# TensorE's order of fills: the transposes, first queries and first keys of layer 1 ahead of the last three fills of layer 0, with new orders on all engines

**Trace summary.** One profiled execution on the slowest core, in us unless ns is written; L12 is line 12 of the kernel. 1 busy time (PEld: TensorE's weight loads), 2 busy tenths in 40 slices (PEclk: granted clock), 3 DMA queues, 4 the chain that ended last, 5 costly groups with the idle time before them and its releaser, 6 DMA issues.

```text
span 1964.3 us, 50135 instructions
## 1 busy us (share of the span) xinstructions
PE 1904.5 (97%) x17612; PEld 1291.2 (66%) x17612; DVE 1747.0 (89%) x4163; ACT 1608.9 (82%) x3022; POOL 1321.3 (67%) x1723
## 2 busy tenths in 40 slices
PE   8999999999999999999999999999999999999797
PEld 4566666766666666666766666676666666666566
DVE  4457999999999999999999999999999999999987
ACT  4447898888879888897988889888888988889877
POOL 4275666867667586666858666685766758666776
PEclk9899999999999999999999999999999999999889
DMA  6116999998999999999999999999999999999987
GB/s 198 60 39 137 182 199 196 182 194 179 201 200 186 191 188 189 190 193 204 178 197 179 194 190 191 203 187 184 187 196 196 195 189 186 182 183 189 196 187 146
DMA packets 917531, 355.67 MB, mean 181 GB/s; under 512 B 798624, under 2 KB 892576, under 8 KB 917280
## 3 DMA queue, kind: packets, MB, share of 16 engines
q1 hardware_dynamic: 917280, 352.47, 90.8%
HBM read 119.54 MB, written 37.75 MB: 80 GB/s over the span
## 4 chain that ended last, share of the span: by engine, by line
PE 56%; DVE 17%; ACT 14%; issue 9%; POOL 3%; DMA 2%; SPq 0%; DVEq 0%; ACTq 0%; POOLq 0%
PE work L746 30%; PE scores L879 5%; PE work L817 5%; PE work L819 4%; DVE scores L1252 4%; PE work L818 4%; DVE p_split L1263 3%; PE heads_out L914 3%; ACT p_split L1068 2%; ACT scores L1049 2%; DVE erow L1173 2%; DVE hw_lo L1135 2%; ACT nat L998 2%; ACT work L1021 2%; PE heads_out L916 2%
## 5 line engine op out<-in xcount | busy, mean ns | idle before, releaser
L1252 DVE CUSTOM_DVE_ANT_0 scores<-scores,bias 128x512 f32<-128x512 f32 x768 | 523.2, 694 | 21.8 <-PE scores L879 20.8
L1049 ACT ACTIVATE scores<-scores,neg_max 128x512 f32<-128x512 f32 x708 | 470.5, 671 | 67.0 <-DVE neg_max L1252 66.8
L1263 DVE SCALAR_TENSOR_TENSOR p_split<-scores,p_split 128x512 f16<-128x512 f32 x708 | 477.9, 682 | 35.8 <-ACT p_split L1068 33.6
L1068 ACT ACTIVATE p_split<-scores 128x512 f16<-128x512 f32 x708 | 422.4, 608 | 6.6 <-DMA pT<-p_split 1.1
L879 PE MATMUL scores<-k_stack,q_stack 96*128 96x512 f16 x768 | 276.0, 385 | 11.9 <-DVE p_split L1263 4.6
L914 PE MATMUL heads_out<-v_sb,pT 128*128 128x66 f16 x2976 | 247.9, 192 | 6.1 <-DMA pT<-p_split 3.6
L914 PEld LDWEIGHTS heads_out<-v_sb,pT 128*128 128x128 f16 x2976 | 211.8, 98 | 44.8 <-issue 8.7
L916 PE MATMUL heads_out<-v_sb,pT 128*128 128x34 f16 x2976 | 238.8, 179 | 0.0
L916 PEld LDWEIGHTS heads_out<-v_sb,pT 128*128 128x128 f16 x2976 | 192.3, 97 | 50.7 <-issue 1.3
L817 PE MATMUL work<-hl_hi,e_hi 128*128 128x386 f32 x512 | 194.6, 380 | 4.5 <-POOL e_lo L1397 2.7
L1407 POOL TENSOR_TENSOR erow<-erow,adjT_sb 128x512 f32<-128x512 f32 x128 | 165.5, 1293 | 35.2 <-ACT erow L979 35.2
(11 more groups left out here) (148 smaller groups left out, 6011.3 us busy)
## 6 DMA issues: line engine op xcount, KB each, us to landing
qk_dram<-qk_split SPq DMA_DIRECT2D x96, 256.0 KB, 3.0
q_stack<-qk_dram SPq DMA_DIRECT2D x144, 128.0 KB, 3.1
k_stack<-qk_dram SPq DMA_DIRECT2D x144, 128.0 KB, 3.6
adjT_sb<-in_adjT SPq DMA_DIRECT2D x64, 256.0 KB, 3.1
bias<-in_adj SPq DMA_DIRECT2D x64, 256.0 KB, 3.3
xT_stage<-in_xT SPq DMA_DIRECT2D x48, 256.0 KB, 3.1
rows<-in_x SPq DMA_DIRECT2D x16, 768.0 KB, 5.2
out<-rows SPq DMA_DIRECT2D x64, 192.0 KB, 2.7
```

Source lines behind the costliest of these rows:

```text
L1049: nc.scalar.activation(exponentials(s), scores[s % SCORES][:, :], ACT.Exp, bias=neg_max[:, s % UNITS:s % UNITS + 1], scale=-1.0).then_inc( ...
L1068: nc.scalar.mul(p_split[:, lane % SPLITS, 0, :], exponentials(s), 1.0 if pooled(s) else P_SCALE).then_inc(p_hi_done, 1)
L1252: nc.vector.tensor_tensor_reduce(out=scores[s % SCORES][:, :], in0=scores[s % SCORES][:, :], in1=bias[:, i, :], scale=-1.0 / SCORE_SCALE, ...
L1263: nc.vector.scalar_tensor_tensor(out=p_split[:, lane % SPLITS, 1, :], in0=exponentials(s), scalar=P_SCALE, in1=p_split[:, lane % SPLITS, 0 ...
```

**Old kernel.**

| what | before |
|---|---|
| time, median of 3 runs | 1967.36 us (1966.89 to 1970.29) |
| the profiled execution | 1966.04 us, span 1964.3 us |
| busy share of TensorE, VectorE, ScalarE, GpSimd | 97%, 89%, 82%, 67% |
| TensorE busy in 980 to 1095 us, in 1095 to 1210 us | 113.70 and 114.03 of 115 us, granted clock 1.00 |
| TensorE busy in 1790 to 1900 us, in 1900 to 1964 us | 95.81 of 110 us at clock 0.89, 51.57 of 64 us at clock 0.88 |
| named waits of TensorE from 170 to 1780 us | 12.0 us |

**Reference program.**

```python
def _L0_gnn_ref(h, adj, W_left, W_right, W_lin, b_lin, ln_a, ln_b):
    ...
    for l in range(2):
        u_left = einsum('bih,bjh->bij', h, h @ W_left[l].T) / temper
        u_right = einsum('bih,bjh->bij', h, h @ W_right[l].T) / temper
        u = u_left * adj_tri + u_left * diag_mask + u_right * swapaxes(adj_tri, 1, 2)
        delta_exp_u = exp(u) * adj
        attention = delta_exp_u / (sum(delta_exp_u, axis=2, keepdims=True) + 1e-10)
        h_lin = h @ W_lin[l].T + b_lin[l]
        h = relu(_layer_norm(attention @ h_lin, ln_a[l], ln_b[l]))
    return h

def _L1_gnn_ref(x, adj, Wq, bq, Wk, bk, Wv, bv, beta):
    q, k, v = (split_heads(x @ W + b) for W, b in ((Wq, bq), (Wk, bk), (Wv, bv)))
    scores = einsum('bhqd,bhkd->bhqk', q, k) / sqrt(HD) + beta * adj
    probs = softmax(where(adj > 0, scores, -9e15))
    return probs @ v

x = layernorm(x + _L0_gnn_ref(x, adj, ...))
x = layernorm(x + _L1_gnn_ref(x, adj, ...))
```

**Change tried.**

`tensor_steps` puts the three transposes `T` of layer 1 and the first `q` and `k` ahead of the last three fills of layer 0 (`u` 2, `lin` 3, `u` 3); in front of them stand eleven fills of layer 0 in place of fourteen. The number of matmuls is the same. In turns where only one of the two layers exists the order of the fills is as it was. The strings of all engines are new; those of TensorE for -1 and 0 are the same.

```diff
@@ tensor_steps
     if n < 0:
         steps += [("warm", 0)]
-    steps += layer0
-    if exists(one):
-        steps += [("T", one, 1, k) for k in range(KB)] + [("q", one, 0), ("k", one, 0)]
+    middle = [("T", one, 1, k) for k in range(KB)] + [("q", one, 0), ("k", one, 0)] if exists(one) else []
+    steps += layer0[:-3] + middle + layer0[-3:]
     if n < 0:
         steps += [("warm", 1)]
     if exists(zero):
...
@@ ORDERS, TENSOR
         'turn': (
-            "K2 F1 K2 F1 G2 F1 G1 F1 G1 K1 G1 K1 F2 K2 F1 G2 F1 G1 K1 F1 K1 F1 G2 K1 F2 K1 G1 K1 F2 K1 G1 F1 "
-            "K1 F1 K1 G3 K1 F1 K2 F1 G1 F1 K1 G1 K1 F2 K1 G1 F1 K1 F1 G1 K1 F2 G1 F1 G1 F1 K1 G1 F1 G1 K1 F1 "
-            "G1 K2 F1 G2 F1 G2 K1 F1 G1 F1 K2 G1 K1 G1 K1 F1 G1 F1 K1 G1 F1 K2 F1 G3 K1 G1 F2 G1 K3 F1 G1 K1 "
-            "G1 F1 G1 K2 F1 K1 G1 F2 G1 K2 F1 K1 G1 F1 G1 F1 K1 G5 F1 G1"
+            "F1 K4 F1 G2 F1 G1 F1 K1 G1 K2 F2 K1 G1 F1 G1 F1 G1 F1 G1 F2 K1 G1 F1 K1 F1 K2 G1 K1 G1 K1 F1 K2 "
+            "G1 F2 G1 K1 F1 G1 K3 F1 G1 F2 G1 F1 K2 F1 G1 K1 F1 K1 G1 F2 G1 K1 F2 G1 F1 G1 F1 K3 F1 G2 F2 K1 "
+            "G1 K1 G1 K2 G2 F2 K2 G2 K1 F1 K1 F1 G1 F1 K1 G1 F1 G1 K1 F1 G1 K1 G2 F2 K1 G2 F1 G2 K1 G1 K1 F2 "
+            "K1 F1 K2 F1 K2 F1 K1 G10 F1 G1"
         ),
...
```

More of the change, by code:

```diff
@@ L266 @@
         -1: (
-            "X1 H1 X2 H2 A7 H1 A2 H1 A3 H1 A5 X1 A1 X1 A1 H2 A2 H1 A8 X1"
+            "H1 X2 H1 X1 H1 A5 H1 A3 H1 A7 H1 A4 X1 A1 H1 A9 H1 X2 H1"
         ),
         0: (
-            "B15 P1 B2 A1 B1 A1 B1 A1 B3 A1 B1 A1 B1 A2 B2 A5 B3 A3 B1 X1 B2 A1 B1 A2 Q2 A3 X1 A1 Q1 A3 Q2 A1 "
-            "Q1 A3 P1 X1"
+            "B17 A2 P1 B1 A1 B4 A1 B1 A2 B2 A1 B8 A2 Q1 A2 Q1 A7 X1 A3 X1 A1 Q2 A3 Q1 A1 Q1 A3 P1 X1"
         ),
         'turn': (
[6 rows of a table removed]
[5 rows of a table added]
         ),
         'drain': (
[5 rows of a table removed]
[5 rows of a table added]
         ),
         'last': (
[3 rows of a table removed]
[3 rows of a table added]
         ),
@@ L295 @@
         -1: (
-            "H2 A1 H1 A10 H1 A3 H1 A3 H1 A4 H1 A5 H1 A2 H1"
+            "H1 A1 H2 A7 H1 A11 H1 A7 H1 A2 H3"
         ),
         0: (
-            "B19 A2 B1 A1 B4 A1 B1 A2 B1 A1 B1 A1 B1 A2 B1 A1 B1 A2 B1 A6 B3 Q2 A6 Q4 A3"
+            "B19 A2 B1 A1 B4 A1 B1 A1 B1 A3 B4 A3 B1 A2 B3 Q2 A11 Q1 A1 Q3 A3"
         ),
         'turn': (
[6 rows of a table removed]
[6 rows of a table added]
         ),
         'drain': (
[4 rows of a table removed]
[4 rows of a table added]
         ),
         'last': (
[3 rows of a table removed]
[3 rows of a table added]
         ),
@@ L322 @@
         -1: (
-            "X3 A2 J1 A2 J1 A1 J1 A1 J1 A5 X2 A1 X1"
+            "X3 A1 J2 A1 J1 A2 J1 A8 X3"
         ),
         0: (
-            "B3 P1 B8 J2 B1 A1 B4 A2 B1 J1 A2 J1 A6 X1 V1 X1 P1 A1 V2 P2 V1 X1"
+            "B5 P1 B6 J1 B5 J1 A1 B1 J2 A2 V1 A2 V1 A6 X1 P1 A1 P1 V1 X1 V1 P1 X1"
         ),
         'turn': (
-            "P1 M1 N1 P1 M1 P1 B1 P1 B4 M1 J1 B1 N1 B5 M1 B1 M1 B1 M1 A1 B3 J1 A1 M1 J1 B1 A3 J1 M1 A5 V1 A1 "
-            "X1 P1 M3 V2 A1 X1 N1 P1 M1 P1 N1 X1 P1 V1"
+            "P1 M1 P2 B1 M1 B1 P1 N1 B2 M1 B2 N1 B4 M1 B1 M1 B1 M1 B2 J1 B2 A1 J1 M1 B1 M1 A1 J1 A1 V1 M1 A1 "
+            "J1 A1 M1 A6 V2 M1 P1 X1 N1 P1 A1 P1 M1 N1 P1 V1 X2"
         ),
         'drain': (
-            "P1 K1 P1 M1 B1 P1 K1 N1 B1 P1 M1 B1 K1 M2 B1 K1 B3 K1 B4 M1 K1 N1 K1 M1 B1 M1 B3 K1 B1 K1 M1 B1 "
-            "P1 M1 K1 V2 P1 M2 P1 N1 K1 M1 V1 P1 V1 N1"
+            "P1 M1 P1 K1 P1 N1 P1 B1 K1 M1 B1 K1 B2 M1 K1 B2 M1 B1 K1 B3 N1 B1 M1 K1 M2 K1 B1 K1 B4 M1 K1 B1 "
+            "M1 P1 K1 M1 P1 M1 V1 N1 P1 V1 M1 K1 P1 N1 V2"
         ),
         'last': (
-            "W1 K1 P1 M1 P1 K1 P1 K1 P1 N1 M1 K1 M1 W1 K1 M1 W1 K1 M1 K1 M1 K1 M1 K1 N1 M1 K1 M2 K1 M1 K1 N1 "
-            "M1 K1 N1 M1 N1 M1 N1"
+            "P1 K1 W1 P1 K1 P1 M1 K1 P1 M1 K1 M1 K1 W2 M1 K1 M1 K2 M1 N1 M1 K1 N1 M1 K1 M1 K1 M2 K1 N1 M1 K1 "
+            "N1 M1 N1 M1 N1"
         ),
@@ L342 @@
         -1: (
-            "X1 H1 X2 H3 J1 H2 J1 H1 J1 X2 H1 J1 H2 X1"
+            "X1 H2 X2 H3 J2 H1 J2 H1 X1 H1 X1 H2 X1"
         ),
         0: (
-            "R1 P1 J1 X1 P1 J3 X1 S1 X1 G1 S1 G1 S2 P1"
+            "R1 P1 J2 X2 J1 P1 J1 S1 G1 P1 S1 G1 S1 X1 S1"
         ),
         'turn': (
-            "K2 G1 P1 K1 X1 K3 N1 K5 J1 K1 G1 K6 S1 K1 J1 K2 N1 K2 R1 K1 S1 K1 J1 G2 K1 J1 K7 P1 K3 X1 K4 S1 "
-            "K1 X1 K1 S1 P1 K2 G1 K1 G1 K1 S1 N1 K1 P1 S1 N1 K1"
+            "P1 K4 X1 K1 G1 K1 G1 K7 N1 K1 J1 K5 N1 K1 S1 K3 R1 K1 S1 K2 G1 K2 G1 K1 J1 K3 X1 J1 K2 J1 K4 S1 "
+            "K6 P1 S1 P2 K2 X1 S1 G2 K1 N2 S1 K1"
         ),
         'drain': (
-            "K5 P1 K1 G1 K4 G1 K5 N1 K6 S1 K2 G1 K3 S1 N1 K1 G1 R1 K8 P1 K3 P1 K5 S1 P1 S1 K1 G1 K1 G1 S2 K3 "
-            "N2"
+            "G1 K5 P1 K2 G1 K5 N1 K9 S1 K2 G1 K1 N1 S1 K3 G1 K2 R1 K3 P1 K5 P1 K3 P1 K3 S1 K1 S1 G1 S1 G1 S1 "
+            "K1 N1 K2 N1 K1"
         ),
         'last': (
-            "K2 P1 G1 K2 G1 K2 S1 K2 S1 K3 G1 K1 G1 K14 N6"
+            "K2 P1 G1 K2 G1 K3 S1 K1 S1 K2 G1 K2 G1 K6 N1 K7 N2 K1 N3"
         ),
```

**Effect.** Run time went up by 3.5%.

The changed kernel takes 2036.53 us (median of 4 runs, 2030.11 to 2040.37) against 1968.82 us before (median of 4 runs, 1966.89 to 1973.7, one more than in the table of before): 1.0346 times as long, 95% interval 1.0326 to 1.0367. The profiled execution took 2030.11 us, its span is 2028.1 us, 63.8 us more than the span before.

What follows compares the result with a forecast made beforehand. The prediction took TensorE to bound the fourteen middle turns; 1967.4 us before, plus 5.6 (14 x 0.4) for the chain from u 3 to ctx, minus 1 at the start, gave 1972 us, 8 times in 10 between 1954 and 1992.

Steps and rivals of the forecast that it cites:

- That TensorE bounds the middle turns, and a new wait there costs its full length every turn: Fourteen middle turns: TensorE busy nearly 114 of every 115 us, 12 us at most to give back, new waits cost fourteen times.
- That T, moved 6 us forward, would still find the norms done: Layer 1's norms before T: 27 us of other fills instead of 33 cover a 32 us chain, expected to shorten and barely fit.
- That the chain behind u 3 takes about 6.2 us, of which 5.8 are covered, so 0.4 us a turn: From u 3 to ctx: 6.2 us chain, 5.8 covered by five score matmuls, seven products, three ctx row blocks; 5.6 us lost altogether.
- That the start gives back 1 us: At the kernel's start the keys come earlier, which gives back about 1 us.
- The worst case that I named: Norm chain ahead of T doesn't shrink: 4 us lost a turn, total over 2010 us; no chance of its own given.

**Why the prediction was wrong.**

**The main cause.** In turns 1 to 14, and in turn 0, TensorE stands still between layer 0's u 3 and the ctx that needs its exponentials, for 2.4 us or more in each middle turn and 4.6 us in turn 0. The exponentials are kept as a high and a low part, and the last low part lands 101.3 us into the turn (turn 5) instead of 96.2 us. The change left too little that was ready until then: the transposes, q and k that had covered the wait (three fills of 0.44 and two of 1.94 us, 5.2 us in all) are done earlier, and the attention steps (score matmuls and products), twelve there in place of nine, wait themselves. With ctx no longer reading the last two of four row blocks of exponentials and seven of the twelve steps moved behind ctx, the kernel took 1979.0 us, 57.5 us less than as changed. In turns 1 to 14, 37.9 of the 52.8 us that they had lost were gone; the rest of the gain lies ahead of turn 1, part of it in a wait that the kernel before has too.

**That TensorE bounds the middle turns, and a new wait there costs its full length every turn.** Right, and the cost went beyond the waits' length (the clock, below). TensorE was busy nearly 114 of 115 us, and the turns grew from 116.3 to 120.1 us on the mean, 52.8 of the 63.8 us of the profiled executions.

**That T, moved 6 us forward, would still find the norms done.** Right: the norms ended 0.4 us before it, 27 us after the last ctx of layer 1 in place of 33. What I didn't ask is what that cost. ScalarE and VectorE run their lists in order, and the norms and the copies of T now stand ahead of layer 0's first exponential: its input was ready at 727.9 us in turn 5, and ScalarE took it at 733.2; before, the two were 0.03 us apart. The Trainium skill says in "PSUM — Partial Sum Buffer", section "Engine vs sequencer instructions", that the queues of ScalarE, VectorE and GpSimd are strictly first in, first out; the 5.3 us here agree with it. GpSimd, busy 65% of the span, then has a run of passes without a break, from 733.9 to 748.4 us. With TensorE's list the same in two kernels that keep T ahead and have q and k behind u 3, and the exponentials moved up in the lists of ScalarE and GpSimd in one of them, and a bank emptied earlier on VectorE, the time was 2014.4 us in place of 2054.6. TensorE's wait for the low part fell from 30.6 to 13.1 us, its wait for that bank from 20.7 us to nothing; the share of each edit was not separated.

**That the chain behind u 3 takes about 6.2 us, of which 5.8 are covered, so 0.4 us a turn.** This step failed, in its cover. The chain was 6.9 us, near enough. The cover was mis-sized: a product's eight matmuls take 0.22 us, where the 5.8 us leave some 0.45 for each product, so the twelve attention steps are 2.6 us and not 4.2; with three row blocks of ctx (1.6 us), 4.2 us against 5.8. And I took those steps to be ready. They are not: score matmuls wait for the low parts of the probabilities of units four back on VectorE, products for ScalarE's sums, 23.5 and 11.4 us in all. In the turns at full clock TensorE is idle for 2.4 us in front of ctx, not 0.4, and a turn takes 119.4 us.

**Two waits, one over the other.** Leaving the last row block of exponentials out of ctx alone left 2029.2 us, moving seven of the twelve attention steps behind ctx alone made it 2065.9 us, both together 1995.3 us, against 2036.5 us as changed. A single wait taken from the list of waits would have told neither: the one that is named (the attention steps') is not the one that remains when it is gone.

**That the start gives back 1 us.** Wrong, and by the same cause: turn 0 has no attention steps, its ctx waits bare, and it took 103.3 us after 93.4; the stretch ahead of it got 0.9 us longer. With turn 0 alone undone the kernel took 2028.6 us.

**What I left out: the clock.** TensorE's granted clock was 1.00 through the middle turns before. After, it falls to its lower level (1.2 of 2.4 GHz) for a while in nine of fourteen turns, each time 97 to 101 us into the turn, between u 3 and ctx and behind these waits: a mean of 0.81 in the stretch from 743 to 749.5 us of turn 5, 0.97 over turn 10, which took 122.3 us where a turn at full clock takes 119.4. The mean of the fourteen is 120.1, so by these lengths I estimate its cost at some 0.7 us a turn, 10 us in all. With the last row block left out of ctx and seven attention steps moved behind it, the clock was 1.00 over turns 1 to 14; with the steps moved alone it was 0.98. The Trainium skill tells of such a clock, going back and forth where TensorE idles briefly between groups of matmuls, in "TensorE: Matmul & The Clock Gate", section "A second HAM failure mode: psum-queue depth-cycling"; the trace agrees, with 0.81 after idle times of 1.55 and 0.82 us.

**The worst case that I named** (a norm chain that doesn't shrink, over 2010 us) has the size of what came, by another way: the norm chain did shrink, and its passes pushed back the next chain. That the size is the same is chance.

**What stays open.** No kernel that computes everything came back to 1967 us. Putting q and k back behind u 3 gave 2078.8, 2098.4 and 2054.6 us with lists that I moved, each with some new wait of its own, and 2014.4 us with the exponentials moved up. So it was not shown that the cover, given back with lists fitted to it, would restore the time; that the stretch from u 3 to ctx holds most of the loss of the middle turns was. With the last two row blocks left out of ctx and the seven steps moved, 14.8 us are left in turns 1 to 14, 1.1 us a turn, and no run tells which wait or list holds them.

**What to carry to other kernels.**

A fill that is moved forward on the bottleneck takes its helpers' passes forward too, and on engines that work in order these push back whatever other chain stood there. Before pricing a move, look for the next wait behind it, ask what covers it now, and count as cover only work whose own inputs are done by then: steps of a pipeline that runs near its rate are not filler. And where two waits overlap, test them in pairs; one at a time, neither shows what it costs.

**What the runs showed that was not expected.**

- The last low part landed 101.3 us into turn 5 both in the changed kernel, with u 3 ending at 94.4 us, and with q and k back behind u 3 and the attention steps spread, with u 3 ending at 92.3 us. In both GpSimd started its first pass of the chain at 84.8 us: with in-order lists a chain can be pinned by where its first pass starts, 16 us earlier, on an engine that is busy 65% of the span. That it was pinned there is read from the rows; the run that started this pass at 81.3 us (low part at 99.2) moved other entries too.
- Moving some dozen entries a turn by hand, q and k back behind u 3 among them, in lists that were fitted to one another, cost 62 us (2098.4 against 2036.5), about as much as the change itself.
